# Layer 3's expert blocks placed with the near sums of wkv instead of with its state part

### Which function is being tuned?

```python
def step(S, inp):                      # wkv, over t, for every batch and head
    r_t, k_t, v_t, w_t = inp
    y = einsum('bhj,bhji->bhi', r_t, S) + sum(r_t * u * k_t, -1, keepdims=True) * v_t
    S = exp(-exp(w_t))[..., None] * S + k_t[..., None] * v_t[..., None, :]
    return (S, y)

idx = argmax(hn2 @ gate_w + gate_b, -1)             # the expert of each token
mid = relu(einsum('th,ehf->etf', hn2, w1) + b1)     # 128 -> 512
y = einsum('etf,efh->eth', mid, w2) + b2            # 512 -> 128
moe = y[idx, arange(tokens)]

x = x + s * g        # s from wkv, g = silu of the expert branch
```

### What was edited?

The 15 blocks move from the state stage to the near stage, one block to each distance 0 to 14. Spread sums use two banks, 4 and 5, one chunk of 512 columns at a time, where they used four banks at once; VectorE multiplies them by v in four operations for a distance where it used one. Banks 6 and 7 serve the experts: 6 the hidden rows, 7 both the turned rows and the result. The hidden rows, the turned rows and the results lie in slots and scratch that the near stage leaves free. The state stage keeps only writes, updates and reads; its reads go to banks 4 to 7 and are added to y at its end.

```diff
 (near stage, VectorE)
+            take_rows(0)
             produce(0)
             produce(1)
             for d in range(WC):
+                weigh(d, 0)
+                weigh(d, 1)
+                if 1 <= d <= n_blocks:
+                    take_result(d - 1)
                 if d + 2 < WC:
                     produce(d + 2)
-                dve.wait_ge(spread_ready, d + 1)
-                bank = kit.psum[:, 4:8, 0:PER * n].rearrange("p b (m t) -> p b m t", t=n)
-                nc.vector.tensor_tensor(Tv, bank, Vv, ALU.mult).then_inc(used, 1)
+                weigh(d, 2)
+                if d + 1 < n_blocks:
+                    take_rows(d + 1)
+                weigh(d, 3)
 (near stage, TensorE)
+            def spread_sums(d, c):
+                if c == 0:
+                    pe.wait_ge(pair, d + 1)
+                if NC * d + c >= 2:
+                    pe.wait_ge(used, NC * d + c - 1)
+                nc.tensor.matmul(spread_bank(d, c), kit.c("head_ones"), ring[d % 4][:, c * PER:(c + 1) * PER, d:],
+                                 start=True, stop=True).then_inc(spread_ready, 1)
+            def turn_rows(b):
+                way.await_rows(pe, b)
+                if b >= 2:
+                    pe.wait_ge(taken, b - 1)
+                ...
+            def second(b):
+                pe.wait_ge(relu_done, HB * (b + 1))
+                pe.wait_ge(x_ready, min(b + 2, n_blocks))
+                ...
+            turn_rows(0)
             for d in range(WC):
-                pe.wait_ge(pair, d + 1)
-                if d >= 1:
-                    pe.wait_ge(used, d)
-                for c in range(NC):
-                    last = nc.tensor.matmul(kit.bank(4 + c)[:, 0:PER * n], kit.c("head_ones"), ...)
-                last.then_inc(spread_ready, 1)
-                if d >= 1:
-                    accumulate(d - 1)
+                spread_sums(d, 0)
+                if 1 <= d <= n_blocks:
+                    second(d - 1)
+                if d < n_blocks:
+                    first(d, 0)
+                if d >= 1:
+                    accumulate(d - 1, 2)
+                spread_sums(d, 1)
+                if d < n_blocks:
+                    first(d, 1)
+                if d >= 1:
+                    accumulate(d - 1, 3)
+                if d + 1 < n_blocks:
+                    turn_rows(d + 1)
+                spread_sums(d, 2)
+                if d < n_blocks:
+                    first(d, 2)
+                accumulate(d, 0)
+                spread_sums(d, 3)
+                if d < n_blocks:
+                    first(d, 3)
+                accumulate(d, 1)
 (state stage, TensorE: for g in range(GROUPS))
                 write(g)
-                first, turn_rows, second of the blocks between writes and reads
+                if g >= 2:
+                    read(g - 2)
 (state stage, VectorE)
-            update(2 * i), take_result(i - 2), update(2 * i + 1), take_rows(i + 1), take_y(c) between
+            the updates of all groups, then:
+            for c in range(NC):
+                dve.wait_ge(y_ready, GROUPS // NC * (c + 1))
+                nc.vector.tensor_tensor(kit.chunk(y, c), kit.chunk(y, c), kit.bank(4 + c), ALU.add)
```

More of the change, by code:

```diff
@@ L1639, in wkv_inputs, with wkv @@
                                   (g, "Wg", g, None, None)], start=way.start)
-def wkv(kit, name, r, kk, v_in, g, v, w, y, rd, t0, t1, head_decay, tail_decay, key_even, key_odd, v_tok):
+def wkv(kit, name, way, r, kk, v_in, g, v, w, y, rd, t0, t1, head_decay, tail_decay, key_even, key_odd, v_tok):
     nc = kit.nc
@@ L1651, in wkv @@
     PER = NWC // NC
+    n_blocks = BLOCKS3
+    hidden_sb = [kit.slot(key_even)[:, a * SEQ:(a + 1) * SEQ].rearrange("p (m t) -> p m t", t=ROWS3) for a in range(2)]
+    x_block = [kit.slot(key_odd)[:, a * ROWS3:(a + 1) * ROWS3] for a in range(2)]
+    rows_out = [kit.scratch[:, a:a + ROWS3] for a in (128, 640)]
+    w1_at, b1_at, w2_at, b2_at = (sum(E3_PIECES[:n]) for n in range(4))
     with Stage(kit, name + "_near") as st:
@@ L1655, in wkv, with spread_bank, _ @@
         added = st.sem("added")
+        x_turned, x_ready, hidden, relu_done, expert_out, taken = map(st.sem, ("x_turned", "x_ready", "hidden", "relu", "out", "taken"))
         block = st.block()
+        def spread_bank(d, c):
+            return kit.bank(4 + c % 2)[:, 0:PER * (WC - d)]
+        @block.sync
+        def _(sp):
+            for i in range(n_blocks):
+                b = i + E3_AHEAD
+                if b < n_blocks:
+                    if b >= E3_ROWS:
+                        sp.wait_ge(way.returned[(b - E3_ROWS) % 2], 32 * ((b - E3_ROWS) // 2 + 1))
+                    way.fetch_rows(sp, b)
+                b = i + E3_RING
+                if b < n_blocks:
+                    sp.wait_ge(taken, i + 1)
+                    way.fetch_weights(sp, b)
         @block.scalar
@@ L1661, in _ @@
                 nc.scalar.activation(kit.chunk(g, c), kit.chunk(g, c), ACT.Silu)
+            for b in range(n_blocks):
+                w = way.weights(b)
+                if b >= 2:
+                    act.wait_ge(expert_out, b - 1)
+                for m in range(HB):
+                    act.wait_ge(hidden, HB * b + m + 1)
+                    nc.scalar.activation(hidden_sb[b % 2][:, m], kit.bank(6)[:, 0:ROWS3], ACT.Relu,
+                                         bias=w[:, b1_at + m:b1_at + m + 1]).then_inc(relu_done, 1)
         @block.vector
@@ L1685, in produce, with weigh, take_rows, take_result @@
                 nc.vector.tensor_tensor(T[:, :, d:], RD[:, :, d:], K[:, :, 0:WC - d], ALU.mult).then_inc(pair, 1)
+            def weigh(d, c):
+                n = WC - d
+                of = slice(c * PER, (c + 1) * PER)
+                dve.wait_ge(spread_ready, NC * d + c + 1)
+                T = ring[d % 4][:, of, d:]
+                nc.vector.tensor_tensor(T, spread_bank(d, c).rearrange("p (m t) -> p m t", t=n), V[:, of, 0:n], ALU.mult).then_inc(used, 1)
+            def take_rows(b):
+                dve.wait_ge(x_turned, b + 1)
+                if b >= 2:
+                    dve.wait_ge(hidden, HB * (b - 1))
+                nc.vector.tensor_copy(x_block[b % 2], kit.bank(7)[:, 0:ROWS3]).then_inc(x_ready, 1)
+            def take_result(b):
+                dve.wait_ge(expert_out, b + 1)
+                if b >= 2:
+                    dve.wait_ge(way.returned[b % 2], 32 * (b // 2))
+                bias = way.weights(b)[:, b2_at:b2_at + P].unsqueeze(1).broadcast_to([P, 2, P])
+                nc.vector.tensor_tensor(rows_out[b % 2].rearrange("p (h n) -> p h n", n=P),
+                                        kit.bank(7)[:, 0:ROWS3].rearrange("p (h n) -> p h n", n=P), bias, ALU.add).then_inc(taken, 1)
+            take_rows(0)
             produce(0)
@@ L1689, in _ @@
             for d in range(WC):
+                weigh(d, 0)
+                weigh(d, 1)
+                if 1 <= d <= n_blocks:
+                    take_result(d - 1)
                 if d + 2 < WC:
                     produce(d + 2)
-                dve.wait_ge(spread_ready, d + 1)
-                n = WC - d
-                bank = kit.psum[:, 4:8, 0:PER * n].rearrange("p b (m t) -> p b m t", t=n)
-                T = ring[d % 4]
-                Tv, Vv = (kit_slot.rearrange("p (b m) t -> p b m t", b=NC) for kit_slot in (T[:, :, d:], V[:, :, 0:n]))
@@ L1697, in _ @@
-                nc.vector.tensor_tensor(Tv, bank, Vv, ALU.mult).then_inc(used, 1)
+                weigh(d, 2)
+                if d + 1 < n_blocks:
+                    take_rows(d + 1)
+                weigh(d, 3)
         @block.tensor
         def _(pe):
-            def accumulate(d):
-                T = ring[d % 4]
-                for c in range(NC):
-                    total = kit.bank(c).rearrange("p (m t) -> p m t", t=WC)[:, :, d:]
-                    last = nc.tensor.matmul(total, kit.c("ident"), T[:, c * PER:(c + 1) * PER, d:], start=d == 0, stop=d == WC - 1)
-                last.then_inc(added, 1)
@@ L1708, in _ @@
-            for d in range(WC):
-                n = WC - d
-                T = ring[d % 4]
-                pe.wait_ge(pair, d + 1)
-                if d >= 1:
-                    pe.wait_ge(used, d)
-                for c in range(NC):
-                    last = nc.tensor.matmul(kit.bank(4 + c)[:, 0:PER * n], kit.c("head_ones"),
-                                            T[:, c * PER:(c + 1) * PER, d:], start=True, stop=True)
-                last.then_inc(spread_ready, 1)
-                if d >= 1:
-                    accumulate(d - 1)
@@ L1720, in _, with accumulate @@
-            pe.wait_ge(used, WC)
-            accumulate(WC - 1)
+            def accumulate(d, c):
+                total = kit.bank(c).rearrange("p (m t) -> p m t", t=WC)[:, :, d:]
+                last = nc.tensor.matmul(total, kit.c("ident"), ring[d % 4][:, c * PER:(c + 1) * PER, d:], start=d == 0, stop=d == WC - 1)
+                if c == NC - 1:
```

(114 more changed lines are left out.)

### What does the profiler show before the change?

The page is one execution under the profiler, slowest core; times in us unless marked ns, Lnnn a source line. Parts: engine busy times, 40 slices in busy tenths (PEclk is TensorE's granted clock), DMA queues, the critical chain, the costliest instruction groups (busy, mean ns, idle before and its releaser), DMA issues. The chain is left out here.

```text
span 1922.9 us, 31233 instructions
## 1 busy us (share of the span) xinstructions
PE 1611.1 (84%) x11260; PEld 832.3 (43%) x11260; DVE 1325.5 (69%) x1775; ACT 1061.0 (55%) x1852; POOL 514.6 (27%) x755
## 2 busy tenths in 40 slices
PE   5279999957899999796797997889999966795995
PEld 3068888833122222385475343212222232264773
DVE  3667677526899999554375554879999947486344
ACT  3568778533689999621332324479999941301223
POOL 0735455420334444162000001123333303000121
PEclk7689999986799999898797798689999978796898
DMA  5524454411422210273100000232220000100331
GB/s 217 170 88 159 151 162 154 133 50 17 51 38 40 38 26 17 57 215 98 37 1 1 0 0 0 33 39 31 32 32 11 9 3 22 49 0 4 91 121 53
DMA packets 74169, 117.87 MB, mean 61 GB/s; under 512 B 18976, under 2 KB 49696, under 8 KB 70464
## 3 DMA queue, kind: packets, MB, share of 16 engines
q1 hardware_dynamic: 59152, 98.52, 20.2%
q0 software_dynamic: 14656, 13.81, 2.4%
q10 hardware_dynamic: 208, 3.55, 0.4%
HBM read 84.21 MB, written 22.39 MB: 55 GB/s over the span
## 5 line engine op out<-in xcount | busy, mean ns | idle before, releaser
L1251 DVE TENSOR_REDUCE scratch<-psum 128x1 f32<-128x1024 f32 x512 | 586.6, 1213 | 23.8 <-PE psum L1150 23.5
L1327 ACT ACTIVATE slots<-psum 128x512 f32<-128x512 f32 x1024 | 557.0, 598 | 72.4 <-PE psum L1165 63.8
L1129 PE MATMUL psum<-slots 128*32 128x256 f32 x4096 | 332.1, 398 | 26.1 <-ACT slots L1137 26.1
L1150 PE MATMUL psum<-slots 48*128 48x512 bf16 x1024 | 330.6, 405 | 13.5 <-DMA slots<-experts 6.3
L1165 PE MATMUL psum<-slots 51*128 51x512 bf16 x1024 | 318.2, 392 | 0.1
L798 PE MATMUL psum<-slots,experts 128*128 128x256 f32 x920 | 210.0, 382 | 0.6 <-DVE slots L929 0.6
L1129 PEld LDWEIGHTS psum<-slots 128*32 128x32 f32 x4096 | 83.9, 108 | 249.9 <-ACT slots L1327 219.0
L798 PEld LDWEIGHTS psum<-slots,experts 128*128 128x128 f32 x920 | 174.3, 192 | 26.7 <-issue 1.4
L1218 POOL DMA_DIRECT2D slots<-scratch x256 | 146.2, 578 | 109.7 <-DVE scratch L1229 104.3
L1150 PEld LDWEIGHTS psum<-slots 48*128 48x128 bf16 x1024 | 57.8, 95 | 248.3 <-DVE scratch L1251 196.6
L2083 POOL DMA_INDIRECT results<-slots x76 | 72.7, 957 | 299.1 <-DVE slots L1942 235.7
(11 more groups left out here) (314 smaller groups left out, 2486.5 us busy)
## 6 DMA issues: line engine op xcount, KB each, us to landing
experts<-experts_in SPq DMA_DIRECT2D x23, 1026.0 KB, 5.0
experts<-experts_in SPq DMA_DIRECT2D x23, 384.0 KB, 3.7
experts<-experts_in SPq DMA_DIRECT2D x15, 578.0 KB, 4.0
slots<-slots SPq DMA_DIRECT2D x61, 129.0 KB, 3.0
experts<-experts_in SPq DMA_DIRECT2D x23, 320.0 KB, 4.9
slots<-experts SPq DMA_DIRECT2D x128, 48.0 KB
experts<-experts_in SPq DMA_DIRECT2D x23, 258.0 KB, 3.4
slots<-results SPq DMA_DIRECT2D x20, 256.0 KB, 4.2
```

Of the source, the lines that this page charges most:

```text
L1129: last = nc.tensor.matmul(kit.bank(7)[32 * j:32 * j + 32, 0:QUARTER], v[:, KT * b + t, h - h % 2:h - h % 2 + 2, :], probs[:, (2 * m + j // ...
L1150: last = nc.tensor.matmul(kit.bank(2 * (n % 2) + c), qs[rows, r, t * P:(t + 1) * P], ks[rows, r, c * CH:(c + 1) * CH], start=True, stop=True)
L1251: nc.vector.tensor_reduce(neg_max[:, g % 4, t:t + 1], wide_a(n), AX.X, ALU.max, negate=True).then_inc(maxed, 1)
L1327: nc.scalar.activation(probs[:, u % RING, :], bank_b(u), ACT.Exp, scale=scale).then_inc(exped, 1)
```

### How long did it take before?

| what | value |
|---|---|
| time, median of 3 | 1917.18 us (1916.7 to 1917.38) |
| the profiled execution's own time | 1924.78 us |
| its span | 1922.9 us |
| TensorE busy | 1611.1 us (84%) |
| VectorE busy | 1325.5 us (69%) |
| ScalarE busy | 1061.0 us (55%) |
| updates of the state (L1917, VectorE, x126) | 35.4 us busy, 281 ns each |
| VectorE's wait ahead of them | 64.7 us, of it 61.4 for the writes (L1840) |

### What did the forecast say?

TensorE was taken to bound the kernel where the change acts. Near stage +70.5 us, state stage -68 us and its closing scatter -1.5 us gave +1, treated as no difference: 1917 us, within 1907 to 1928.

### Did it help?

Run time stayed within half a per cent, down by 0.33%.

| | before | after |
|---|---|---|
| time, median of 20 | 1916.12 us (1907.07 to 1925.43) | 1909.91 us (1903.35 to 1915.39) |
| span of the profiled execution | 1922.9 us | 1905.3 us |
| near stage, first to last instruction | 71.9 us | 131.5 us |
| state stage, first to last instruction | 119.5 us | 53.3 us |

The ratio is 0.9967 with a 95% interval of 0.9953 to 0.9981: a gain of 0.33%, about 6 us. The spans differ by 17.6 us, but 10.8 us of that are there before the near stage starts (1668.20 us before, 1657.41 us after), where the code is the same. From the start of the near stage to the last instruction of the kernel the two traces take 251.9 and 245.1 us: 6.8 us less, which agrees with the median.

The account below looks back on a forecast made before the run.

Parts of the forecast that it names:

- the three outcomes: For the whole kernel, chances of 0.35 for faster, 0.29 for the same, 0.36 for slower.
- TensorE bounds both stages: TensorE bounds the kernel where the change acts; state stage without blocks: VectorE sets the pace, about 1.3 us a group.
- The near stage grows by 70.5 us: Near stage: fifteen blocks 70 us, less 4 us hidden weight loads, plus 1.5 us turning first rows and 3 us waits.
- the forecast's +1 us: Whole kernel: +70.5 us near stage, -68 us state stage, -1.5 us at its end; not a defensible difference.
- The 4.7 us: TensorE cost of one block, read in the old state stage: a pair with block 6.67 us, without 1.96.
- No gap for the blocks to fill: Near stage: TensorE busy 15.00 of 15 us at clock 1.00, so blocks lengthen it by their own TensorE time.
- The state stage loses 68 us, and 1.5 us at its end: State stage falls from 119.4 to 51 us; 1.5 us less because it no longer closes on a block's scatter.
- ten groups at half clock and then 1.3 us each: State stage: 10 groups at 1.8 us on TensorE, then 22 at 1.3 us on VectorE, 47 us.
- "Work that now runs at full clock": Blocks run at full clock in the near stage instead of at 0.56; set against the +1 sum, without a size.
- The half clock at the start of the stage: Old state stage began at clock 0.56; in the new one TensorE's 0.98 us a group becomes some 1.8 at first.
- The way to slower: State stage: gaps in every group keep the clock low throughout, 32 x 1.8 = 58 us, kernel 1928 us; slower's chance 0.36.

### Why the prediction came out as it did

The forecast was 1917 us, no change, from 1907 to 1928; measured were 1909.91 us against 1916.12, 0.33% faster. The time lies in the range, near its lower end, and of the three outcomes the forecast gave slower the largest chance.

The main cause of the gain is that expert weights no longer arrive late. In the old state stage the weights of a block were mostly asked for 4.1 us before its first product. Two fetches took 5.6 and 5.1 us, TensorE waited 1.33 and 0.96 us for them, and behind the first wait the granted clock fell from 1.00 to 0.50 for some 10 us. With only VectorE's taking of a block's result moved ahead of one update in the old kernel, so that the weights are asked for 5.8 us ahead, the waits and the fall were gone, the state stage went from 119.5 to 112.0 us, and the kernel took 1911.44 us. From the start of the near stage to the last instruction that kernel took 244.9 us, the changed kernel 245.1 and the old one 251.9. In the new place the weights are asked for at least 11.2 us ahead, there is no wait for them, and the clock is 1.00 from 1667 us to the end of the near stage.

Beyond that the new place is worth next to nothing, because two effects of nearly equal size meet. With weights on time the blocks cost 61.2 us in the old place (244.92 - 183.76) and 54.6 us in the new one (245.13 - 190.53), 6.6 us less. But with the blocks' work left out of both kernels, the new form took 190.53 us from the near stage to the end and the old one 183.76, 6.8 us more (8.7 more in the near stage itself, 80.6 against 71.9 us).

- **TensorE bounds both stages.** Right for the near stage: with the blocks it was busy 119.73 of 122 us. For the new state stage the forecast had VectorE set the pace at 1.3 us a group, and that was wrong: TensorE did, at half clock and 1.61 us a group.
- **The near stage grows by 70.5 us (15 blocks at 4.7 us, 4 us of hidden weight loads, 3 us of waits, 1.5 us of start).** This is the term that was mis-sized, and it is nearly the whole distance between the forecast's +1 us and the measured change: from its start to the start of the next stage the near stage grew by 63.3 us, of which 3.7 are the wait for the last scatter at its end, so 59.6 for the work. The 4.7 us were the price of a block between small matmuls at full clock; between long ones a first product starts the next instruction after 0.44 us in place of 0.53 to 0.63, and a block takes 3.8 us. The page "TensorE: Matmul & The Clock Gate" of the Trainium skill, section "Step-by-step: what each phase is for", states that a weight load can be pulled ahead of matmuls in flight; the 0.44 us behind long matmuls agree with that, though no run here took the overlap away.
- **No gap for the blocks to fill.** True of the old form, not of the new one: without the blocks' work the new near stage took 80.6 us against 71.9, with 9.5 us in which TensorE waited for a bank, and with the blocks that wait was 0.3 us. The forecast had no term for the split into two banks; it came out as gaps that cost nothing once filled.
- **The state stage loses 68 us, and 1.5 us at its end.** The sum was right, 66.2 and 3.7 us, 69.9 together, but not its parts. The forecast had ten groups at half clock and then 1.3 us each; all 32 ran at 0.50 and 1.61 us, and the stage took 53.3 us, not 51. And the wait for the scatter did not go: it moved to the end of the near stage, 3.7 us here and there.
- **"Work that now runs at full clock" set against +1 us.** There was nothing to set against it. The -68 us were taken from the measured length of the old stage, 119.4 us, and so already held everything the old stage lost to half clock and to waits. The forecast saw the half clock at the start of that stage but not the second fall behind the late weights; the 7.5 us that the second one was worth went into its sum unseen.
- **The half clock at the start of the stage.** Whether there is time in it stays open. With matmuls in the far stage to warm the clock, the old state stage lost only 2.3 us, but the clock fell again 2.3 us into it and was at a mean of 0.57 over the first 20 us, against 0.53 before.
- **The way to slower: half clock through the whole state stage, 58 us, 1928 us.** The half clock came, at 1.61 us a group, not 1.8; by an estimate it cost about 11 us against the 1.27 us a group that the stage showed for some 4 us after a warm far stage ((1.61 - 1.27) x 32). The total was still faster, since the near stage grew by 7 us less than forecast.

### What carries over to other kernels?

Before two kinds of work are put together in another order, look in the old place for short waits on a DMA and read the granted clock right behind them: here 1.3 us of waiting came with some 10 us at half clock, and issuing the fetch one VectorE step earlier was worth as much as rebuilding two stages. Compare how long before its use a fetch is issued with how long the slowest one takes: 4.1 against 5.6 us was too little; with 5.8 us ahead none was late. A block's price read between small matmuls is not its price between long ones, and what is left behind when the wide matmuls go is not the old stage less the blocks: it may run at half clock. A length that was measured already holds its waits and its slow clock, and they are not to be counted again beside it. A stage that ends on a GpSimd scatter hands that wait to whichever stage gets the work.

### What did the runs show of the hardware?

TensorE recorded as busy 20.00 of 20 us was still granted only 0.50, the level of 1.2 GHz, and so through the 53.3 us of 64 x 64 state reads and 32 x 64 writes; it was the same with a 128 x 256 matmul added in 24 of the 32 groups (80.1 us of stage). The same writes and reads with a block's twelve products to every two groups also began at 0.50, for some 19 us, but then rose to 1.00 and stayed there where no weights were late. After a warm far stage the small matmuls kept 1.00 for some 4 us, then fell. What makes the difference stays open.

A wait of 1.33 us was followed by some 10 us at half clock, in a stage whose matmuls are in part small. With matmuls added to the far stage ahead of it the same stage showed a wait of 1.25 us at 1823.38 us, and its first products took 1.22 us in place of 0.70 from 1826.16 on. A wait of 0.96 us, later in the old state stage, was not followed by a fall. The section "HAM oscillation — how this bites in real kernels" of the page "TensorE: Matmul & The Clock Gate" of the Trainium skill describes a clock that falls behind waits for DMA of about 3 to 5 us; here it fell behind shorter ones. That the wait is the cause rests on the one run that took it away, with 1.00 from there to the end of the stage.
